# Four transformer layers with routed experts: layer 2's way up in rounded parts, its bias in ScalarE's copy, layer 0's gate factors multiplied during the scatter

## The diff under test

Layer 2: the input tile and the first matrix are split into a rounded part (float32r) and a rest. ScalarE rounds the input of each tile and VectorE subtracts; for the weights ScalarE rounds and GpSimd subtracts, expert by expert, during layer 2's attention. The rounded weights lie where the value tile of the small attentions lies, which is cleared after layer 2's experts instead of before. The way up is three products. Its bias is transposed once into a table of 4 x 23 columns and added, with the Relu, in ScalarE's copies behind the transposes of the hidden values: four copies of 128 columns in place of one of 512. The bias of the way down is two products of rounded parts. Layer 0: TensorE's products for the gate factors, and ScalarE's copies of them, come after the router.

```diff
@@ GpSimd, layer 2 @@
-                    pool.memset(v2_both[:, 0:2 * T * 4 * 32], 0.0).then_inc(s["zeros_ready"], 1)
+                    pool.wait_ge(s["b2h_ready"], 1)
+                    pool.tensor_tensor(b2l[:, :], b2w[:, HIDDEN[2]:BIAS], b2h[:, :].bitcast(F32), ALU.subtract
+                                       ).then_inc(s["b2l_ready"], 1)
...
+                if l == 2:
+                    W = WB[0][:, 0:E * PW[2]].rearrange("p (e n) -> p e n", e=E)
+                    for e in range(E):
+                        pool.wait_ge(s["whi_ready"], e + 1)
+                        pool.tensor_tensor(W[:, e, 0:HIDDEN[2]].bitcast(F32R), W[:, e, 0:HIDDEN[2]],
+                                           whi2[:, e, :].bitcast(F32), ALU.subtract).then_inc(s["wlo_ready"], 1)
...
+                if l == 2:
+
+                    pool.memset(v2_both[:, 0:2 * T * 4 * 32], 0.0).then_inc(s["zeros_ready"], 1)
@@ TensorE, gate_factors @@
-                pe.wait_ge(s["sub_done"], T)
-                pe.wait_ge(s["pt_ready"], 2 * T)
+                pe.wait_ge(s["ssq_ready"], T)
@@ TensorE, experts: up, then down @@
+                            for k in range(4):
+                                mm = pe.matmul(psB1[:, k * NT:(k + 1) * NT], b2w[:, k * P:(k + 1) * P],
+                                               pick2[0:E, :].bitcast(F32), start=True, stop=True, skip_group_check=True)
+                            mm.then_inc(s["b1_done"], 1)
...
                         if l == 2:
-                            pe.matmul(o, pick2[0:E, j:j + 1].to_broadcast([E, P]), b2w[:, 0:HIDDEN[2]],
-                                      start=True, stop=False, skip_group_check=True)
-                        pe.matmul(o, xT[j % 3][:, :], weights(j, b * n, (b + 1) * n), start=(l != 2), stop=True,
-                                  skip_group_check=True).then_inc(s["u_done"], 1)
+                            hi = whi2[:, bass.ds(where[j], 1), :].rearrange("p a n -> p (a n)")
+                            pe.matmul(o, xhi[j % 3][:, :], hi, start=True, stop=False, skip_group_check=True)
+                            pe.matmul(o, xhi[j % 3][:, :], weights(j, a, z).bitcast(F32R), start=False, stop=False,
+                                      skip_group_check=True)
+                            mm = pe.matmul(o, xlo[j % 3][:, :], hi, start=False, stop=True, skip_group_check=True)
...
                     if l == 2:
-                        pe.matmul(o, pick2[0:E, j:j + 1].to_broadcast([E, P]), b2w[:, HIDDEN[2]:BIAS],
-                                  start=True, stop=False, skip_group_check=True)
+                        for i, part in enumerate((b2h, b2l)):
+                            pe.matmul(o, pick2[0:E, j:j + 1].to_broadcast([E, P]), part[:, :],
+                                      start=(i == 0), stop=False, skip_group_check=True)
@@ TensorE and ScalarE, the order of the layers @@
                 if l == 0:
-                    gate_factors()
                     norm_transpose(1)
                 route(l)
+                if l == 0:
+                    gate_factors()
+                    pe.wait_ge(s["wba_ready"], E // 2)
                 experts(l)
@@ ScalarE, layer 2 @@
+                def round_weights(e):
+                    act.wait_ge(s["w0_loaded"], 16 * 2 * E)
+                    W = WB[0][:, 0:E * PW[2]].rearrange("p (e n) -> p e n", e=E)
+                    act.activation(whi2[:, e, :], W[:, e, 0:HIDDEN[2]], ACT.Copy).then_inc(s["whi_ready"], 1)
...
-                    act.activation(hT[j % 3][:, 0:KT[l] * P], psHT[:, j % 2, 0:KT[l] * P],
-                                   ACT.Copy).then_inc(s["hT_ready"], 1)
+                    if l == 2:
+                        for k in range(KT[l]):
+                            a = act.activation(hT[j % 3][:, k * P:(k + 1) * P], psHT[:, j % 2, k * P:(k + 1) * P],
+                                               ACT.Relu, bias=b1T[:, k, j:j + 1])
+                    else:
+                        a = act.activation(hT[j % 3][:, 0:KT[l] * P], psHT[:, j % 2, 0:KT[l] * P], ACT.Copy)
+                    a.then_inc(s["hT_ready"], 1)
...
+                def round_input(j):
+                    act.wait_ge(s["xT_done"], n0 + j + 1)
+                    act.wait_ge(s["u_done"], u0 + max(0, j - 2) * parts)
+                    act.activation(xhi[j % 3][:, :], psX[:, j % 2, :], ACT.Copy).then_inc(s["xhi_ready"], 1)
...
                 for i in range(NT + 3):
+                    if l == 2 and i + 1 < NT:
+                        round_input(i + 1)
@@ VectorE, layer 2 @@
-                            ins = dve.tensor_scalar(dst, psU[:, q % 2, 0:n], 0.0, None, ALU.max)
+                            ins = dve.tensor_copy(dst, psU[:, q % 2, 0:n])
...
-                    dve.tensor_copy(xT[j % 3][:, :], psX[:, j % 2, :]).then_inc(s["x_taken"], 1)
+                    if l == 2:
+                        dve.wait_ge(s["xhi_ready"], j + 1)
+                        dve.tensor_tensor(xlo[j % 3][:, :], psX[:, j % 2, :], xhi[j % 3][:, :].bitcast(F32),
+                                          ALU.subtract).then_inc(s["x_taken"], 1)
+                    else:
+                        dve.tensor_copy(xT[j % 3][:, :], psX[:, j % 2, :]).then_inc(s["x_taken"], 1)
```

More of the change, by code:

```diff
@@ L149, in build @@
         b2w = sb("b2w", [E, BIAS])
-        pick2 = sb("pick2", [P, NT])
+        b2h, b2l = sb("b2h", [E, D], F32R), sb("b2l", [E, D], F32R)
+        pick2 = sb("pick2", [P, NT], F32R)
+        b1T = sb("b1T", [P, 4, NT])
+        whi2 = v2_both[:, :].bitcast(F32R).rearrange("p (e n) -> p e n", e=E)
         hb = sb("hb", [P, 2, 512])
@@ L178, in build @@
             xT = [sb(f"xT{r}", [P, P], within=ffn) for r in range(3)]
+            xhi = [sb(f"xhi{r}", [P, P], F32R, within=ffn) for r in range(3)]
+            xlo = [sb(f"xlo{r}", [P, P], F32R, within=ffn) for r in range(3)]
             gs = sb("gs", [P, 2, 512], within=ffn)
@@ L195, in build @@
         psM = PS[:, 7, :]
+        psB1 = PS[:, 6, 2 * P:2 * P + 4 * NT]
         psKV = PS[:, 4:6, :]
@@ L213, in build @@
             xs_zeroed dest_set copy_ready slots_ready scattered map_ready
-            xT_done x_taken u_done silu_done h_ready hT_done hT_ready y_done yo_ready
+            xT_done xhi_ready x_taken whi_ready wlo_ready b2h_ready b2l_ready b1_done u_done silu_done h_ready hT_done hT_ready y_done yo_ready
             x_ready stored""".split()
@@ L405, in gate_factors @@
                 pe.wait_ge(s["load_par"], 16)
-                pe.wait_ge(s["sub_done"], T)
-                pe.wait_ge(s["pt_ready"], 2 * T)
+                pe.wait_ge(s["ssq_ready"], T)
                 a = PARAMS["wan"][0]
                 for e in range(E):
-                    mm = pe.matmul(psN[e // 2][:, (e % 2) * 256:(e % 2 + 1) * 256],
+                    mm = pe.matmul(PS[:, e // 2, (e % 2) * 256:(e % 2 + 1) * 256],
                                    par[:, a + e // 2 * P:a + (e // 2 + 1) * P], wb8[:, e, :], start=True, stop=True)
@@ L729, in up @@
                         if l == 2:
-                            pe.wait_ge(s["load_bias"], 16)
+                            pe.wait_ge(s["wlo_ready"], E)
+                            pe.wait_ge(s["b2l_ready"], 1)
+                            for k in range(4):
+                                mm = pe.matmul(psB1[:, k * NT:(k + 1) * NT], b2w[:, k * P:(k + 1) * P],
+                                               pick2[0:E, :].bitcast(F32), start=True, stop=True, skip_group_check=True)
+                            mm.then_inc(s["b1_done"], 1)
                         find_expert(0)
@@ L738, in up @@
                         o = psU[:, q % 2, 0:n]
+                        a, z = b * n, (b + 1) * n
                         if l == 2:
-                            pe.matmul(o, pick2[0:E, j:j + 1].to_broadcast([E, P]), b2w[:, 0:HIDDEN[2]],
-                                      start=True, stop=False, skip_group_check=True)
-                        pe.matmul(o, xT[j % 3][:, :], weights(j, b * n, (b + 1) * n), start=(l != 2), stop=True,
-                                  skip_group_check=True).then_inc(s["u_done"], 1)
+                            hi = whi2[:, bass.ds(where[j], 1), :].rearrange("p a n -> p (a n)")
[4 more added lines that the diff above has]
+                        else:
+                            mm = pe.matmul(o, xT[j % 3][:, :], weights(j, a, z), start=True, stop=True,
+                                           skip_group_check=True)
+                        mm.then_inc(s["u_done"], 1)
                 def turn_hidden(j):
@@ L877, in gate_factors @@
                     act.wait_ge(s["wba_done"], k + 1)
-                    act.activation(W[:, 2 * k:2 * k + 2, 0:MADE[0]], psN[k].rearrange("p (e f) -> p e f", e=2),
+                    act.activation(W[:, 2 * k:2 * k + 2, 0:MADE[0]], PS[:, k, :].rearrange("p (e f) -> p e f", e=2),
                                    ACT.Copy).then_inc(s["wba_ready"], 1)
@@ L961, in body @@
```

(15 more changed lines are left out.)

## The computation

```python
# layer 0: the gate product has two factors, W_A (8 x 64 x 128) and W_B (8 x 256 x 64)
gate_hidden = einsum('nh,erh->ner', x, W_A)
scores = sqrt(sum(gate_hidden ** 2, -1))            # the router's scores
g = einsum('ner,efr->nef', gate_hidden, W_B)
up = einsum('nh,efh->nef', x, W_up)
y = einsum('nef,ehf->neh', silu(g) * up, W_down)
# layer 2: hidden width 512, with biases
h = relu(einsum('td,edh->eth', xf, w1) + b1[:, None, :])
y = einsum('eth,ehd->etd', h, w2) + b2[:, None, :]
out = einsum('etd,te->td', y, gf)
```

## Baseline

| | before |
|---|---|
| median of 3 runs | 744.12 us (743.31 to 752.78) |
| the profiled execution's own time | 751.55 us |
| its span in the profile | 749.8 us |
| granted TensorE clock, mean | 0.797 of full |
| TensorE matmul busy | 502.2 us (67%) |
| VectorE busy | 378.1 us (50%) |
| ScalarE busy | 229.5 us (31%) |
| GpSimd busy | 189.2 us (25%) |

### Its profile

The page is one execution under the profiler, slowest core; times in us unless marked ns, Lnnn a source line. Parts: engine busy times, 40 slices in busy tenths (PEclk is TensorE's granted clock), DMA queues, the critical chain, the costliest instruction groups (busy, mean ns, idle before and its releaser), DMA issues. The chain is left out here.

```text
span 749.8 us, 13880 instructions
## 1 busy us (share of the span) xinstructions
PE 502.2 (67%) x4717; PEld 349.1 (47%) x4717; DVE 378.1 (50%) x1189; ACT 229.5 (31%) x483; POOL 189.2 (25%) x196
## 2 busy tenths in 40 slices
PE   4777208965872099937999882399999644530792
PEld 2455005743652068827788761145555423420461
DVE  4496703426877344445676756022222268864351
ACT  2445303643432046601433240012222322210361
POOL 4300162643104414421000005202222220025263
PEclk9699757995886589958999996559999855555797
DMA  9922012234000121150000001100100200001222
GB/s 346 353 117 111 12 48 62 64 130 167 3 2 25 39 51 54 31 196 2 2 2 3 2 1 37 47 18 27 32 23 15 61 0 1 1 15 43 63 67 96
DMA packets 27235, 44.36 MB, mean 59 GB/s; under 512 B 5186, under 2 KB 16992, under 8 KB 26784
## 3 DMA queue, kind: packets, MB, share of 16 engines
q1 hardware_dynamic: 22000, 34.46, 13.9%
q0 software_dynamic: 4992, 8.48, 3.4%
q10 hardware_dynamic: 176, 0.53, 0.3%
HBM read 30.14 MB, written 15.14 MB: 60 GB/s over the span
## 5 line engine op out<-in xcount | busy, mean ns | idle before, releaser
L373 POOL DMA_INDIRECT ys<-yo,dest_i x92 | 90.4, 983 | 186.9 <-ACT yo L1009 157.2
L367 POOL DMA_INDIRECT xs<-XM,slot_i x64 | 62.4, 974 | 264.1 <-DVE slot_i L1320 246.7
L742 PE MATMUL PS<-WB,xT 128*128 x230 | 109.0, 574 | 1.6 <-DVE xT L1384 1.6
L721 PE MATMUL PS<-con,xt 128*128 128x128 f32 x92 | 27.9, 303 | 78.7 <-DMA xt<-xs 78.7
L762 PEld LDWEIGHTS PS<-WB,hT 128*128 128x128 f32 x506 | 67.4, 193 | 26.8 <-issue 20.9
L762 PE MATMUL PS<-WB,hT 128*128 x506 | 76.8, 286 | 0.1
L996 ACT ACTIVATE gs<-PS 128x176 f32<-128x176 f32 (+2 forms) x92 | 31.1, 338 | 113.7 <-PE PS L742 113.2
L1374 DVE TENSOR_TENSOR hb<-gs,PS 128x176 f32<-128x176 f32 (+2 forms) x92 | 33.4, 363 | 59.7 <-ACT gs L996 58.8
L1382 DVE COPY gain_t<-xt 128x1 f32<-128x1 f32 x92 | 13.9, 152 | 91.0 <-PE PS L721 57.3
L1009 ACT ACTIVATE yo<-PS,gain_t 128x128 f32<-128x128 f32 x92 | 33.8, 368 | 83.5 <-PE PS L762 82.0
L1002 ACT ACTIVATE hT<-PS 128x256 f32<-128x256 f32 (+2 forms) x92 | 42.4, 461 | 37.1 <-PE PS L750 35.5
(11 more groups left out here) (179 smaller groups left out, 885.3 us busy)
## 6 DMA issues: line engine op xcount, KB each, us to landing
xt<-xs SPq DMA_DIRECT2D x92, 65.0 KB
WB<-in_pack SPq DMA_DIRECT2D x8, 544.0 KB, 15.6
xs<-hb SPq DMA_DIRECT2D x1, 4225.0 KB, 23.8
yb<-ys SPq DMA_DIRECT2D x8, 512.0 KB, 4.5
WB<-in_pack SPq DMA_DIRECT2D x8, 512.0 KB, 8.4
WB<-in_pack SPq DMA_DIRECT2D x8, 320.0 KB, 6.3
WB<-in_pack SPq DMA_DIRECT2D x8, 256.0 KB, 11.0
wid<-in_wide SPq DMA_DIRECT2D x1, 2048.0 KB, 8.0
```

Of the source, the lines that this page charges most:

```text
L367: pool.indirect_dma_start(xs, bass.IndirectOffsetOnAxis(slot_i[:, 2 * t + k:2 * t + k + 1], 0), XM[:, t, k, :], None).then_inc(s["scattere ...
L373: pool.indirect_dma_start(ys, bass.IndirectOffsetOnAxis(dest_i[:, j:j + 1], 0), yo[r][:, :], None, bounds_check=2 * N - 1, oob_is_err=Fals ...
L721: pe.transpose(psX[:, j % 2, :], xt[r][:, 0:D], c("ident")).then_inc(s["xT_done"], 1)
L742: pe.matmul(o, xT[j % 3][:, :], weights(j, b * n, (b + 1) * n), start=(l != 2), stop=True, skip_group_check=True).then_inc(s["u_done"], 1)
```

## Forecast, written ahead of the run

The prediction took TensorE to bound layer 2's expert stage. From 744 us it subtracted 27 us for that stage (25 and 10 saved, 5 and 3 given back) and 3 us for layer 0, giving 714 us, range 702 to 727.

## Measured

Change in run time: -4.6%.

The changed kernel took 714.27 us (median of 3 runs, 707.76 to 715.5) against 744.12 us; the ratio of the runs is 0.954, with a 95% interval of 0.943 to 0.965. The gain is real and the predicted 714 us was met, but by a sum whose terms were off in opposite directions, as the traces show. That the figures agree so closely is luck.

The account below looks back on a forecast made before the run.

Parts of the forecast that it names:

- That TensorE limits the stage and ScalarE's six small jobs stay hidden: Layer 2's expert stage: TensorE is the limit; ScalarE's some six jobs at 0.37 us, 2.2 us a tile, stay below it.
- A tile from 4.15 to about 2.85 us, saving 1.3 us: Layer 2's expert stage, higher clock: bias product gone, three rounded products at 0.8 us; 19 tiles save 25 us.
- The bias was put at 1.05 us: Layer 2's way up: the bias product holds TensorE for 1.05 us a tile, and the change takes it out altogether.
- The rounded parts were put at 0.26 us: Layer 2's way up: three rounded passes of 0.25 to 0.3 us, 0.8 us together, replace a float32 product of 1.06 us.
- The low clock: First 22 us of layer 2's expert stage: four tiles save some 2.4 us each, 10 us; more slow tiles give back 5.
- the fill: Layer 2's expert stage: gives back about 3 us of the saving.
- the forecast of the stage: Layer 2's expert stage: all its terms together save 27 us.
- A clock that stays low longer because TensorE has less to do, 725 us: TensorE's clock: a milder miss that would still leave the kernel at 725 us; no chance of its own given.
- Layer 0: 3 us gained: Path to layer 0's router: eight gate products (4.2 us) and four evictions leave it, partly hidden already; 3 us saved.
- Rounded passes at the float32 pace, 765 us: Layer 2's way up: three cost 3.15 us against 2.11, 23 tiles lose 24 us; slower by over 2% has chance 0.04.
- The sum, 714 us: Whole kernel: 744 less 27 for layer 2's stage and 3 for layer 0; faster by over 2% has chance 0.86.

## Looking back

### Why the prediction was right, and where it was wrong

The main cause of the gain: layer 2's bias product of the way up, which multiplied only 8 rows of the 128 (8 deep), left TensorE. It cost more than its own duration. With the bias moved to ScalarE's copies and a plain float32 product for the way up, layer 2's expert stage took 70.8 us instead of 107.8, 37.0 of the 39.9 us that the whole change took off it, and the kernel 708.5 us. With the bias product left in and only its depth changed from 8 rows to 128 the kernel before took 727.2 us and the stage 82.0 us. There the short bias of the way down was made 128 rows deep as well. With the rounded products, and only the depth of the way up's bias changed, the stage fell from 108.8 to 85.4 us and the kernel from 746.1 to 728.2 us. Some 3 us of both kernels' gains belong to the bias table's later load and not to the depth.

- **That TensorE limits the stage and ScalarE's six small jobs stay hidden.** Right: 1.81 us of ScalarE in a tile of 2.70 us.
- **A tile from 4.15 to about 2.85 us, saving 1.3 us.** Measured 2.70 us, saving 1.45. The parts were mis-sized. The bias was put at 1.05 us; taking it out, with one float32 product left for the way up, gave 1.29 us, since the products on both sides of it had been held up by 0.2 us as well. The rounded parts were put at 0.26 us; they gave 0.16 us over that one float32 product, which without the bias product ahead of it takes 0.95 us, not 1.06. The three rounded products take 0.87 us.
- **The low clock.** The prediction let it last as long as before, 22 us, counted 10 us gained in it, and gave back 5 us for further tiles in it and 3 us for the fill. This is the step that failed most. It fell from 23.7 to 8.5 us, and the stage lost 39.9 us instead of 27. 23 tiles of 1.45 us are 33.4 us; the remaining 6.5 us lie near 7.6 us, half of the 15.2 us by which the stretch at half clock was shorter. Of the 13 us that the forecast of the stage was short, 3 are the tile's (0.15 us in each of 19); the rest, 10, falls to the low stretch and the fill. In three traces with the 8-row bias product TensorE ran at 1.2 GHz for 23.3, 23.7 and 37.2 us, with no gaps once the stage had filled; in five without it, or with it over 128 rows, for 5.3 to 8.5 us.
- **A clock that stays low longer because TensorE has less to do, 725 us.** It did not come in the changed kernel, whose clock rose earlier; with the rounded products and the bias product kept the low clock did last longer, 37.2 us.
- **Layer 0: 3 us gained.** Wrong in sign: from the last residual to the router's slots it is 23.1 to 23.4 us in four traces with the gate products in front and 24.1 to 25.2 us in four with them behind. The products had been hidden: VectorE's normalization takes 3.8 us in any case, and in the trace of the kernel before they ended 0.3 us ahead of its first rows. In the three other traces with them in front they ran at the lower clock and held the transposes back by 0.6 to 0.8 us, and the slots still came no later. With them in front the scores ran at 2.4 GHz and took 7.04 to 7.14 us; with them moved the scores began at 1.2 GHz and took 7.93 to 9.05 us.
- **Rounded passes at the float32 pace, 765 us, as the way to the other side.** It did not come: such a pass took 0.23 us against 0.43 us for each of the two passes of a float32 product. But rounding with the bias product kept brought only 746.1 us, a ratio of 0.994 to the 751.14 us that the kernel before took beside it.
- **The sum, 714 us.** The measured 714.27 us agrees by luck: a term too small by 13 us met two things on the other side, the loss in layer 0 where 3 us of gain had been counted, and a median of the kernel before that two short runs out of three had set at 744.12 us, where 13 later runs gave 751.14 us. The span of the profiled executions fell by 37.3 us, not 30.

The traces show that weights beside an 8-row product were not loaded ahead, and that the clock rose late with it. Why the chip does either they don't show, nor why the clock rose later still (37.2 us) with the rounded products behind the bias product.

### What to carry to other kernels

A product with few rows costs the same columns as a full one, and here cost 0.2 us more around it, and the clock stayed low for 17 and 32 us longer than with its rows filled: look for such products in the trace by their form (8*128), and either move them to another engine or fill their rows with zeros, which took a table of 128 rows and a choice that reaches all of them. Splitting float32 into rounded parts is worth pricing against the float32 product without its bad neighbours: here three rounded products took 0.87 us of a tile where the float32 product took 0.95, which leaves little. Before work is moved off a path, compare when its successor starts with when its input is ready; if the successor already starts as soon as its input lets it (0.40 us behind VectorE's first rows here, in the trace before with the work in front and in the one after with it moved), the work is hidden, and the clock at which the successor runs may hang on it.

### What the runs showed of the hardware

- TensorE at 1.2 GHz for 23 to 37 us, with no idle time in the records once the stage had filled, then a rise to 2.4 GHz; with the bias product of the way up over 128 rows instead of 8, 5.3 us (nothing else in the stage changed) and 6.3 us (the bias of the way down filled too). The load of the larger table moved, long before this stage. Once the clock had risen, the 8-row products did not bring it down: in the kernel before it was 1.00 of full from 504 to 580 us.
- The weights of a product behind an 8-row one were loaded at its start instead of 0.42 us ahead.
- The changed kernel still has 8-row products in its way down, and the gap is there: ahead of their weight load the loader stood idle 0.36 us in each tile. Filling them was not tried on that kernel.
- A rounded (float32r) product of 512 columns is one pass, 0.23 us ahead of the next at 2.4 GHz and 0.43 us at 1.2 GHz (484.87 to 485.30 in the low stretch); a pass of float32 is 0.43 and 0.85 us.
